# First attention in double steps: two score blocks, a maximum, two value blocks, a maximum, with the row job of the next unit behind the last scores

**Trace summary.** One profiled execution on the slowest core, in us unless ns is written; L12 is line 12 of the kernel. 1 busy time (PEld: TensorE's weight loads), 2 busy tenths in 40 slices (PEclk: granted clock), 3 DMA queues, 4 the chain that ended last, 5 costly groups with the idle time before them and its releaser, 6 DMA issues.

```text
span 1292.5 us, 14696 instructions
## 1 busy us (share of the span) xinstructions
PE 1087.5 (84%) x5484; PEld 627.2 (49%) x5484; DVE 833.1 (64%) x1246; ACT 646.8 (50%) x793; POOL 472.8 (37%) x224
## 2 busy tenths in 40 slices
PE   2557989989989989999999656888888888867998
PEld 2545545545545545544544554642322323326888
DVE  5655686787777787787664464588888887616000
ACT  2443545545545544554543143147778776835233
POOL 3121766767666667667668010040000000003300
PEclk8578999999999999999999878569999999977999
DMA  5934111211211111211210004701211111000000
GB/s 136 133 84 129 33 46 36 58 42 40 57 41 38 53 49 31 60 41 36 56 25 17 9 10 156 268 1 47 64 38 63 48 39 38 7 25 1 25 13 13
DMA packets 45314, 68.10 MB, mean 53 GB/s; under 512 B 11238, under 2 KB 32041, under 8 KB 45017
## 3 DMA queue, kind: packets, MB, share of 16 engines
q1 hardware_dynamic: 32700, 60.89, 17.7%
q10 hardware_dynamic: 12544, 6.29, 1.7%
HBM read 26.15 MB, written 20.45 MB: 36 GB/s over the span
## 4 chain that ended last, share of the span: by engine, by line
PE 63%; DVE 23%; ACT 5%; issue 4%; DMA 2%; SPq 2%; ACTq 0%; POOL 0%; DVEq 0%; POOLq 0%
PE PS L1231 13%; PE PS L1182 7%; PE PS L1364 7%; PE PS L1318 6%; DVE MC L903 6%; DVE MC L1001 5%; PE PS L1216 5%; PE PS L1157 5%; PE PS L1217 4%; PE PS L1470 4%; DVE RQ L916 3%; PE PS L1433 3%; DVE STAT L821 2%; PE PS L1306 2%; PE PS L1281 2%
## 5 line engine op out<-in xcount | busy, mean ns | idle before, releaser
L556 POOL TENSOR_TENSOR PA<-PA 128x1024 f32<-128x1024 f32 x144 | 341.9, 2374 | 101.5 <-ACT PA L695 91.5
L903 DVE TENSOR_REDUCE MC<-PS 128x1 f32<-128x1024 f32 x192 | 233.4, 1216 | 135.3 <-PE PS L1182 134.6
L695 ACT ACTIVATE PA<-PS 128x1024 f32<-128x1024 f32 x192 | 196.7, 1026 | 180.0 <-PE PS L1217 180.0
L1001 DVE TENSOR_REDUCE MC<-PS 128x1 f32<-128x512 f32 x384 | 239.7, 683 | 52.8 <-PE PS L1318 52.8
L748 ACT ACTIVATE PA<-PS 128x1024 f32<-128x1024 f32 x192 | 194.0, 1024 | 63.1 <-PE PS L1350 61.0
L1231 PE MATMUL PS<-PA,V 128*64 128x512 f32 x768 | 186.2, 605 | 0.4 <-ACT DRO L677 0.3
L1318 PE MATMUL PS<-QK 64*128 64x512 f32 x384 | 145.4, 490 | 36.4 <-DVE MC L1001 27.1
L1216 PE MATMUL PS<-QK 128*128 128x512 f32 x384 | 161.0, 419 | 0.2 <-ACT QK L670 0.2
L1182 PE MATMUL PS<-QK 128*128 128x512 f32 x384 | 128.3, 415 | 37.0 <-DVE MC L903 37.0
L1217 PE MATMUL PS<-QK 128*128 128x512 f32 x384 | 152.1, 396 | 0.0
L519 POOL COPY BIG<-BIG 128x256 f32<-128x256 f32 x12 | 4.8, 402 | 401.0 <-ACT BIG L629 401.0
(11 more groups left out here) (158 smaller groups left out, 1384.2 us busy)
## 6 DMA issues: line engine op xcount, KB each, us to landing
QK<-QK SPq DMA_DIRECT2D x48, 256.0 KB, 2.9
VD<-BIG ACTq DMA_DIRECT2D x16, 384.0 KB, 3.1
V<-VD SPq DMA_DIRECT2D x12, 512.0 KB, 3.9
DRO<-RQ SPq DMA_DIRECT2D x192, 32.0 KB, 1.8
QK<-QI SPq DMA_DIRECT2D x12, 512.0 KB, 3.7
QK<-KI SPq DMA_DIRECT2D x12, 512.0 KB, 4.7
KI<-PA SPq DMA_DIRECT2D x12, 384.0 KB, 7.7
QI<-QK SPq DMA_DIRECT2D x6, 384.0 KB, 6.9
```

Of the source, the lines that this page charges most:

```text
L556: nc.gpsimd.tensor_tensor(psum_of(u), prob(g), psum_of(u), ALU.add).then_inc(psum_step, 1)
L695: nc.scalar.activation(prob(g).rearrange("p (x n) -> p x n", x=2), slot(k), ACT.Exp, scale=D1 ** -0.5)\
L903: nc.vector.tensor_reduce(MC[:, u % 2, i:i + 1], B1, AX.XY, ALU.max, negate=True).then_inc(rowmax, 1)
L1001: nc.vector.tensor_reduce(MC2[:, n % 2, i, e, hh:hh + 1], PS[:, (2 * w + e) % 3, :], AX.X, ALU.max)\
```

**Starting point.**

| | before |
|---|---|
| median of 3 runs | 1292.0 us (1291.39 to 1293.07) |
| profiled execution | 1294.35 us, span 1292.5 us |
| PE busy (matmul) | 1087.5 us, 84% of the span |
| PEld (weight load) | 627.2 us, 49% |
| DVE | 833.1 us, 64% |
| ACT | 646.8 us, 50% |
| POOL | 472.8 us, 37% |
| chain that ended last | PE 63%, DVE 23%, ACT 5%, issue 4% |

**Reference program.**

```python
qkv = jnp.einsum('bnd,od->bno', x, qkv_w) + qkv_b
q, k, v = jnp.split(qkv, 3, axis=-1)          # each then (B, 12, 1024, 64)
scores = jnp.einsum('bhnd,bhmd->bhnm', q, k) / jnp.sqrt(jnp.float32(H))
attn = jax.nn.softmax(scores, axis=-1)
out = jnp.einsum('bhnm,bhmd->bhnd', attn, v)
```

**Change tried.** TensorE's loop over a unit goes two blocks at a time. A double step was: scores, maximum, (values of two blocks), scores, maximum. It is now: two blocks of scores, a maximum, values of two blocks, a maximum. The projection `a_job` stands behind the two score blocks, and `d_job` behind the values. The row job of the next unit stood before the last score block of a unit, behind the values; it now stands behind the last score block and one maximum job, ahead of the values, and its place in the ring moves accordingly. ScalarE's order follows: the copy of the maximum rows comes after the unit's last exponential, and `high`, `copy_o` and `high_w` come one block later. VectorE's and GpSimd's orders are untouched.

```diff
@@ -310,9 +310,9 @@
         for u in range(NU):
             for i in range(KB):
+                RING1.append(("C", u, i))
                 if i == KB - 1 and u + 1 < NU:
                     RING1.append(("M", u + 1))
-                RING1.append(("C", u, i))
@@ -685,8 +685,6 @@
             for u in range(NU):
                 for i in range(KB):
-                    if i == KB - 1 and u + 1 < NU:
-                        max_rows(u + 1)
                     k, g = RING1_NO["C", u, i], KB * u + i
...
@@ -694,11 +692,13 @@
                     nc.scalar.activation(prob(g).rearrange("p (x n) -> p x n", x=2), slot(k), ACT.Exp, scale=D1 ** -0.5)\
                         .then_inc(exp1_done, 1)
-                    if i in A_AT and u + 2 < NU:
-                        high(u + 2, A_AT[i])
-                    if i == 0 and u > 0:
+                    if i == KB - 1 and u + 1 < NU:
+                        max_rows(u + 1)
+                    if i - 1 in A_AT and u + 2 < NU:
+                        high(u + 2, A_AT[i - 1])
+                    if i == 1 and u > 0:
                         copy_o(u - 1)
-                    if i == 2 and (u + 3) % WG == 0 and u + 3 < NU:
+                    if i == 3 and (u + 3) % WG == 0 and u + 3 < NU:
                         high_w((u + 3) // WG)
@@ -1250,21 +1250,24 @@
             for u in range(NU):
-                for i in range(KB):
-                    if i == KB - 1 and u + 1 < NU:
-                        m_job(u + 1)
+                for i in range(0, KB, 2):
+                    w = KB * (u + 1) + i + LEAD
                     c_job(u, i)
+                    c_job(u, i + 1)
                     if i in A_AT and u + 2 < NU:
                         a_job(u + 2, A_AT[i])
-                    w = KB * (u + 1) + i + LEAD
                     if w < KB * NU:
                         b_job(w)
-                    if i % 2 == 0 and KB * u + i > 0:
+                    if i == KB - 2 and u + 1 < NU:
+                        m_job(u + 1)
+                    if KB * u + i > 0:
                         v, j = (u, i - 2) if i else (u - 1, KB - 2)
                         pv(v, j)
                         pv(v, j + 1)
                     if i == D_AT and u > 0:
                         d_job(u - 1)
+                    if w + 1 < KB * NU:
+                        b_job(w + 1)
```

**After the run.** New time over old: 1.0393, so slower.

The changed kernel takes 1343.7 us (median of 4 runs, 1342.68 to 1344.63) against 1291.7 us before (1290.03 to 1293.07): 1.0393 times the time, 95% interval 1.0374 to 1.0411, or 52 us slower.

The account below looks back on a forecast made before the run. The prediction took TensorE to set the first attention's pace, about 24.3 us a unit, mostly waiting for VectorE's row maximum. Loss of 42 less 13 gained gave +29 us, taken as +24: 1316 us, range 1280 to 1328.

Parts of the forecast that it names:

- The mechanism of the wait: Row job, first attention: GpSimd's addition starts just ahead of the split and holds it; TensorE open 1.8 to 2.0 us a unit.
- The step that failed: TensorE at the row job: 1.8 to 2.0 us open in 22 units, counted as about 42 us lost.
- A second, smaller step: Splits of the maxima: some slip in ahead of GpSimd's addition, so +24 us was taken in place of +29.
- The 13 us of gain: Maximum jobs, first attention: short waits for VectorE's row maximum go, 15 us of 28.3 stay; about 13 us gained.
- The way to the other side: Split gets in before GpSimd's addition, lasts 0.4 us, row job hardly waits, 13 us gain remains: 1279 us; faster 0.22.

**Why the prediction came out too low.**

The main cause of the 52 us: the row job, which turns the next unit's maxima into rows, was moved from behind the value products to in front of them, directly behind a maximum job. There TensorE has nothing to cover the split of the maxima, which VectorE can't finish while GpSimd's addition runs; TensorE stands 1.66 us in nearly every unit, and in 16 of 22 units it then runs the value products at a granted clock of 0.52 to 0.65. With GpSimd's addition made to wait for the split, and nothing else altered, the kernel took 1280.3 us in place of 1343.7 us.

- **The mechanism of the wait was right.** The prediction said that GpSimd's addition would begin 3.4 us after the column sums, just ahead of the split at about 3.6 us, and hold it to its end, so that the row job would wait 1.8 to 2.0 us a unit, 42 us in all. In the changed kernel the addition began 3.36 us and the split 3.58 us after the sums; the split took 2.19 us. The row job waited 36.2 us by the records. With GpSimd's addition made to wait for the split the kernel was 38 us faster than with the wait left in place but filled with six thrown-away matmuls a unit (1318.45 - 1280.32). So 42 us was 4 to 6 us too long. The Trainium skill, page "SBUF — State Buffer", section "Who interferes with whom", has the rule: a VectorE instruction with two SBUF inputs and a GpSimd instruction that reads SBUF take turns, and the one that starts first blocks the other for its whole length. The traces agree: the split, which reads two SBUF operands, lasted 2.19 us beside an addition and 0.20 us without one, while `low`, VectorE's instruction for the low parts of the projected queries and keys, with one input from PSUM and one from SBUF, kept its 751 ns mean in both kernels (two of them took 1.53 us in the midst of an addition, at 452.95 us before and at 424.87 us after).
- **The step that failed: a stall of TensorE was priced by its length alone.** The sum had 42 us of waiting less 13 us gained and nothing for what comes behind the wait. The granted clock of the value products fell from 1.00 to between 0.52 and 0.65 in 16 of 22 units, and there they took 2.9 to 3.6 us in place of 1.94 us. Six thrown-away matmuls in the wait brought the clock back to 1.00 and the time from 1343.7 to 1318.45 us: this left-out term is 25 us. With it the prediction's own sum is 42 - 13 + 25 = 54 us, and with 36 to 38 us for the wait 48 to 50 us, against 52 measured. The Trainium skill, page "TensorE: Matmul & The Clock Gate", section "Part 1: The HAM clock gate (the "warmup" mystery)", says that the throttled state is the default and that activity releases it. The runs agree as far as they go: with TensorE at work in the wait the granted clock stayed at 1.00.
- **A second, smaller step failed too.** The prediction took 5 us off because some splits would slip in ahead of the addition. None of those in the steady part did: the first instruction of the 21 splits between 170 and 850 us lasted 2177 to 2196 ns. The likely reason, argued and not tried, is that the chain from the column sums to both instructions is the same in each unit, so that a lead of 0.2 us falls the same way every time.
- **The 13 us of gain were right in size by luck, not for the reason given.** The prediction took them from shorter waits at the maximum jobs. Those waits fell from 28.3 to 12.3 us, but projections that now wait for VectorE took 8.2 us back. With the addition held behind the split every unit takes about 24.3 us, as an ordinary unit did before (24.26 us). What vanished is a surplus in every fourth unit (26.6 us before): there VectorE takes the low parts of the new weights, in two instructions that in the kernel before lay beside GpSimd's additions and took 4.55 us, as these lines of its timeline show; in double steps they took 0.76 us.

```profile
455.80 4.88 POOL L556 TENSOR_TENSOR PA<-PA 128x1024 f32<-128x1024 f32 x2 [1.14 <-ACT PA L695]
...
456.42 4.55 DVE L884 TENSOR_TENSOR WL<-WRAW,WH 128x256 fp32r<-128x256 f32 x2
```

Five such units at 2.35 us are 12 us. That this makes up the gain is read from the traces; no run changed it alone.

- **The way to the other side was a real one.** The prediction named 1279 us for a split that gets in ahead of the addition; with the addition made to wait for it the kernel took 1280.3 us. That the two numbers lie so near rests on the lucky 13 us above.
- **The double steps were not at fault.** With the row job alone put back behind the values the kernel took 1297.0 us, 1.0027 times the kernel before (1.001 to 1.0044), and the split was still held for 2.20 us: nearly harmless where other work of TensorE covers it. A unit took 25.08 us, 0.8 us more than with the addition held back, and a part of that is another wait, that of the next scores for the copied rows.

**What to carry to other kernels.**

Before moving a job up in TensorE's queue, look at what its old place hid: the late split of the maxima cost the row job 0.6 us in all behind 1.9 us of other work, and 36.2 us in front of it. Be wary of a short instruction that lasts far longer than its elements need and ends as another engine's instruction does: here it was held (2.19 in place of 0.20 us), the order of start decided, and making the holder wait was the cheaper side. Price a repeated stall of TensorE by the granted clock of the work behind it as well as by its length; if the stall can't be removed, filling it with other matmuls tells the two apart.

**What the runs showed of the hardware.**

The clock fell after short standstills: TensorE waited 0.53 us and then 1.67 us, with a maximum job between, and ran the products from 437.06 us at 0.56 of full speed. Much the same two waits (the second was 1.66 to 1.75 us, and 2.91 us once) led to a fall in 16 of 22 units and to none in 6 (at 382.46 us the row job and the values behind it ran at 1.00 after a wait of 1.68 us); what decides between them these runs do not settle. With 1.4 us of the second wait filled the granted clock was 1.00 from 170 to 725 us, as it was in the kernel before from 170 to 700 us; in the changed kernel it was 0.95 from 170 to 750 us.
